# Pre-adding two of three vector components on VectorE in the first edge stage of a graph network

## The chip, the core and the metric

One core of a Trainium2 chip runs the kernel. TensorE (PE) multiplies matrices from SBUF into PSUM, VectorE (DVE) and GpSimd (POOL) work on elements, ScalarE (ACT) copies out of PSUM, and SyncE (SP) issues most DMAs. The engines run their own instruction lists and meet at semaphores. The metric is the device time of one execution in microseconds (us); lower is better.

## The reference, cut to what matters

Two message-passing layers run on a graph of 50,000 nodes and 25,000 edges. The change lies in the update of the first one. With `xs`, `xv` the 64 scalars and 32 vectors of the edge's own end, and `a0`, `a1` those of the message that reaches it:

```
u0 = einsum('nu,nv,uvw->nw', xs, a0, Wu_ss) * INV64 \
   + einsum('nui,nvi,uvw->nw', xv, a1, Wu_vv) * (INV_SQRT3 * INV32)
u1 = einsum('nu,nvi,uvw->nwi', xs, a1, Wu_sv) * INV_SQRT2048 \
   + einsum('nui,nv,uvw->nwi', xv, a0, Wu_vs) * INV_SQRT2048
```

In the second term of `u0` the weight `Wu_vv` does not depend on the component `i` of the vectors, so the three components' products may be added before the weight is applied.

## The kernel before, in words

The function `stage_edges0` walks 25,000 edges in 50 steps of 500 (four tiles of 125), so a row of 500 numbers is one quantity of 500 edges. Step `c` works on group `c`, writes group `c-1` out (`o`), prepares the message of group `c+1` (`n`) and fetches rows for group `c+2` (`n2`).

The sum over `u` and `v` for `u0` is made from *duos*: a tile of 128 partitions by 2 x 500, each partition a product of one `u` with one `v`. SP spreads the factors over 128 partitions by DMA (`e_x_s`, `e_a_s` for scalars, `e_x_v`, `e_a_v` for vectors, lines 711 to 760). DVE or POOL multiplies them into a duo (`pairs_scalar`, `pairs_vector`: lines 875 and 883 on DVE, 807 and 815 on POOL), and PE multiplies each duo by its weights into one PSUM bank, `ps_u` (`sum_duo`, line 1017). There are 16 scalar duos and 12 vector duos, four for each of three components. The strings `SS` and `VV` say which engine makes each (`D` or `P`); each engine has four buffers in rotation, and waits for PE before it writes one again (`duo_buffer`).

PE's step has two parts. The **first part** holds the 16 scalar duos, and between them the rows that go out (`out_rows`, `sum_tiles`) and the transposes of the next group (`turn`). The **second part** begins with `vector_weights` (line 1057) and has eight rounds `a`. In a round PE makes two weight tiles in PSUM (`ps_y`, three banks), DVE multiplies each by the three components (`weigh`, line 908, 128x1500), and PE sums that (`sum_vector`, line 1068). The vector duos are placed by `VV_AT`, two in each of rounds 0 to 5. Rounds 1 and 3 also hold the next group's message (lines 1038 to 1050), for which DVE first scales three tiles (`scale`, lines 890 to 892) and later reads `ps_m` (lines 896 and 900). All lists are written out in this order by hand; nothing reorders them.

POOL's step was: six scalar duos, targets, a scatter-add, the indices, then eight vector duos with scatters (line 830) and gathers (lines 797 and 799) between them.

Of the kernel before, what the change touches and what calls it, by code (L numbers as in the profile page):

```python
# [23 lines left out]
P = 125  # L24
# [12 lines left out]
TPG = 4  # L37
# [519 lines left out]
def stage_edges0(nc, T, W, sem, N, NT, DR):  # L557
# [12 lines left out]
    SS, VV = "PDDPDDPDDPDDPDPD", "PDPPDPPDPPDP"  # L570
# [3 lines left out]
    NB = {"D": 4, "P": 4}  # L574

# [4 lines left out]
    VV_AT = {a: (2 * a, 2 * a + 1) for a in range(6)}  # L580
# [24 lines left out]
    with ExitStack() as ctx:  # L605
# [3 lines left out]
        def pb(name):  # L609
# [12 lines left out]
        duo = {e: [sb(f"e0_duo{e}{k}", [128, 2, GE]) for k in range(NB[e])] for e in "DP"}  # L622
        prod = [sb(f"e0_prod{k}", [128, 3, GE]) for k in range(3)]
# [7 lines left out]
        ps_y = [pb(f"e0_ps_y{k}") for k in range(3)]  # L631
        ps_m, ps_u, ps_r = pb("e0_ps_m"), pb("e0_ps_u"), pb("e0_ps_r")
# [4 lines left out]
         zeroed, agg_cleared, stored, scalar_spread, vector_spread) = (  # L637
# [4 lines left out]
                "scalar_spread", "vector_spread"))  # L642
# [34 lines left out]
        with nc.Block() as block:  # L677
            @block.sync
            def _(sp):
# [106 lines left out]
            def _(pool):  # L786
# [46 lines left out]
                def step(o, c, n, n2):  # L833
                    if c:
                        for q in range(len(SS)):
                            if SS[q] == "P":
                                pairs_scalar(*c, q)
                    if o:
                        targets(*o)
                        scatter(*o, 0)  # L840
                    if n2:
                        indices(*n2)
                    j = 0
                    for q in range(len(VV)):
                        if VV[q] == "P":
                            if c:
                                pairs_vector(*c, q)
                            j += 1
                            if o and j in (2, 4, 6):
                                scatter(*o, j // 2)  # L850
                            if n2 and j in (3, 5):
                                gather(*n2, j // 2 - 1)
                    for j in range(2, TPG):
                        if n2:
                            gather(*n2, j)
# [7 lines left out]
            def _(dve):  # L863
# [14 lines left out]
                def pairs_vector(c, b, q):  # L878
                    if OF["D"][NS["D"]] == len(SS) + q:
                        dve.wait_ge(vector_spread, 288 * (c + 1))  # L880
                    out = duo_buffer(dve, c, len(SS) + q)
                    i, k, m = q // 4, q % 4 // 2, q % 2
                    nc.vector.tensor_tensor(out[:, :, :], bcast(x_v[:, i, k, :], 1, 2), a_v[:, i, 2 * m:2 * m + 2, :],  # L883
                                            ALU.mult).then_inc(made_d, 1)
# [9 lines left out]
                def turn_message(c, b):  # L894
                    dve.wait_ge(p1_made, c + 1)
                    nc.vector.tensor_tensor(turn_v[:, :], ps_m[0:VD, 0:GE], dirs[:, :], ALU.mult).then_inc(p1_used, 1)

                def add_message(c, b):
                    dve.wait_ge(p2_made, c + 1)
                    nc.vector.tensor_tensor(aT_v[:, :], ps_m[0:VD, 0:GE], turn_v[:, :], ALU.add).then_inc(msg_made, 1)  # L900

                def weigh(c, b, y):
# [3 lines left out]
                    a, w = y // 2, ps_y[y % 3][:, 0:GE]  # L906
# [3 lines left out]
                def step(o, c, n, n2):  # L910
# [8 lines left out]
                    for a in range(8):  # L919
# [75 lines left out]
            def _(pe):  # L995
# [7 lines left out]
                def sum_duo(c, b, q):  # L1003
# [4 lines left out]
                    pe.wait_ge(made[e], c * len(OF[e]) + OF[e].index(q) + 1)  # L1008
# [3 lines left out]
                    else:  # L1012
                        v = q - len(SS)
                        first = 32 + 4 * (v % 4 // 2) + 2 * (v % 2)
# [18 lines left out]
                def message(c, b):  # L1033
# [8 lines left out]
                    wait_for(pe, msg_made, c, NG)  # L1042
                    nc.tensor.matmul(ps_m[0:VD, 0:GE], ws[:, 2 * S0:2 * S0 + VD], hT_s[:, :], start=True,
                                     stop=True).then_inc(p1_made, 1)

                def message_rest(c, b):
                    pe.wait_ge(p1_used, c + 1)
                    wv = T["w_msg_v"]
                    nc.tensor.matmul(ps_m[0:VD, 0:GE], wv[:, S0:S0 + VD], far_v[:, :], start=True, stop=False)
                    nc.tensor.matmul(ps_m[0:VD, 0:GE], wv[:, S0 + VD:S0 + 2 * VD], hT_v[:, :], start=False,  # L1050
                                     stop=True).then_inc(p2_made, 1)

                def vector_weights(c, b, a):
# [42 lines left out]
                def step(o, c, n, n2):  # L1096
# [12 lines left out]
                    for a in range(8):  # L1109
# [707 lines left out]
```

## Time and profile before

| what | value |
|---|---|
| median of 3 runs | 5597.5 us (5586.79 to 5606.14) |
| the profiled execution | 5608.36 us, span 5606.6 us |
| the stretch from 600 to 4150 us, this stage | PE busy 3167.59 us, DVE 2522.09, POOL 2674.72 of 3550 us |
| granted TensorE clock there, DMA share | 0.95 of full speed, 0.64 |

### The profile page before, as it was taken

To read this page: it belongs to the slowest core of one execution; us is meant where nothing else is said; L and a number is where in the kernel's file an instruction comes from. 1 tells how busy PE (TensorE), PEld (TensorE's weight loads), DVE (VectorE), ACT (ScalarE), POOL (GpSimd) and SP (SyncE) were. 2 spreads that over 40 slices of the span, in tenths; PEclk is the share of its full clock that TensorE was granted. 3 is DMA by queue.
4 is the path that set the end of the run, shared out by engine and by line. 5 is a ranking of instruction groups with operands and counts; after the bars stand their busy time and mean duration, and the time that the engine had idled before them with its cause. 6 is when DMAs were issued, how large, how long until landed. Compare 5 with 4: busy or idle time off the path is not lost. (4 is left out here: it accounts for less than half of the span.)

```text
span 5606.6 us, 76843 instructions
## 1 busy us (share of the span) xinstructions
PE 4741.8 (85%) x23337; PEld 2180.6 (39%) x23337; DVE 3729.4 (67%) x5965; ACT 1495.7 (27%) x3216; POOL 3875.5 (69%) x2151
## 2 busy tenths in 40 slices
PE   4886888888888888888988888899857777776999
PEld 3663222222222222222222222222226666675666
DVE  4885767776677767776777777776654444454887
ACT  4553000000000000000000000000016666663776
POOL 1224777777777777777777777777657777774666
PEclk9887999999999999999999999999978777787999
DMA  6886656666666666666666666666533333335886
GB/s 189 290 291 199 168 147 157 160 159 162 161 163 151 162 162 163 164 163 161 159 162 163 164 163 158 160 153 158 140 75 60 62 62 61 60 54 176 308 308 234
DMA packets 620052, 897.80 MB, mean 160 GB/s; under 512 B 211382, under 2 KB 563297, under 8 KB 619966
## 3 DMA queue, kind: packets, MB, share of 16 engines
q1 hardware_dynamic: 402063, 809.96, 50.7%
q0 software_dynamic: 214400, 85.00, 10.5%
q10 hardware_dynamic: 3503, 1.79, 0.1%
q8 instruction: 42, 0.69, 0.1%
q14 instruction: 44, 0.36, 0.0%
HBM read 653.65 MB, written 241.31 MB: 160 GB/s over the span
## 5 line engine op out<-in xcount | busy, mean ns | idle before, releaser
L815 POOL TENSOR_TENSOR e_duoP<-e_x_v,e_a_v 128x1000 f32<-128x1000 f32 x400 | 1070.9, 2786 | 41.3 <-PE e_ps_u L1017 23.6
L807 POOL TENSOR_TENSOR e_duoP<-e_x_s,e_a_s 128x1000 f32<-128x1000 f32 x300 | 705.4, 2366 | 487.5 <-PE e_ps_u L1017 470.9
L1017 PE MATMUL e_ps_u<-e_duoD,t_w_pair 128*64 128x500 f32 x2800 | 793.4, 647 | 129.2 <-DVE e_duoD L875 129.2
L875 DVE TENSOR_TENSOR e_duoD<-e_x_s,e_a_s 128x1000 f32<-128x1000 f32 x500 | 729.5, 1501 | 188.0 <-PE e_ps_u L1017 180.0
L1017 PE MATMUL e_ps_u<-e_duoP,t_w_pair 128*64 128x500 f32 x2800 | 761.9, 636 | 11.8 <-POOL e_duoP L807 11.8
L908 DVE TENSOR_TENSOR e_prod<-e_ps_y,e_x_v 128x1500 f32<-128x1500 f32 x400 | 683.6, 1709 | 120.9 <-PE e_ps_r L1068 120.9
L830 POOL DMA_INDIRECT x<-e_total,e_put x200 | 505.8, 2529 | 279.2 <-issue 232.2
L908 DVE TENSOR_TENSOR e_prod<-e_ps_y,e_a_v 128x1500 f32<-128x1500 f32 x400 | 683.2, 1708 | 6.1 <-PE e_ps_y L1057 2.7
L1057 PE MATMUL e_ps_y<-e_sT,t_w_vec 64*128 64x500 f32 x1600 | 451.0, 641 | 225.3 <-DVE e_prod L908 225.3
L1068 PE MATMUL e_ps_r<-e_prod,t_sum_a 128*32 128x500 f32 x2400 | 407.0, 584 | 29.4 <-DVE e_prod L908 29.4
L1068 PE MATMUL e_ps_r<-e_prod,t_sum_x 128*32 128x500 f32 x2400 | 416.3, 596 | 0.0
L1017 PEld LDWEIGHTS e_ps_u<-e_duoD,t_w_pair 128*64 128x64 f32 x2800 | 172.9, 144 | 510.9 <-issue 270.9
L1228 POOL DMA_INDIRECT e_x1r<-x,e_starts x200 | 287.9, 1440 | 93.0 <-issue 46.7
L1258 DVE BATCH_NORM_STATS2 e_stat<-e_x1r 125x6 f32<-125x160 f32 x200 | 50.3, 314 | 443.8 <-DMA e_x1r<-x,e_starts 443.8
L1057 PEld LDWEIGHTS e_ps_y<-e_sT,t_w_vec 64*128 64x128 f32 x1600 | 121.6, 186 | 560.4 <-DVE e_prod L908 437.3
L961 ACT COPY e_sums<-e_ps_u 128x500 f32<-128x500 f32 x50 | 28.8, 576 | 1162.3 <-PE e_ps_u L1017 1162.3
L1017 PEld LDWEIGHTS e_ps_u<-e_duoP,t_w_pair 128*64 128x64 f32 x2800 | 171.9, 142 | 401.5 <-issue 297.8
L479 POOL TENSOR_TENSOR n_hit<-n_same,t_earlier 125x1000 f32<-125x1000 f32 x50 | 106.7, 2134 | 299.7 <-DVE n_same L431 299.7
L883 DVE TENSOR_TENSOR e_duoD<-e_x_v,e_a_v 128x1000 f32<-128x1000 f32 x200 | 305.5, 1527 | 1.1 <-PE e_ps_u L1017 1.1
L1506 PE MATMUL e_ps<-e_same,e_mid_s 125*96 125x125 f32 x400 | 113.8, 381 | 215.4 <-DVE e_hid L1298 215.4
L799 POOL DMA_INDIRECT e_rows<-h,e_ends x200 | 251.6, 1258 | 60.9 <-issue 58.5
L797 POOL DMA_INDIRECT e_rows<-h,e_ends x200 | 256.2, 1281 | 45.2 <-issue 43.3
(200 smaller groups left out, 8248.2 us busy)
## 6 DMA issues: line engine op xcount, KB each, us to landing
e_a_v<-a_v SPq DMA_DIRECT2D x600, 250.0 KB, 6.3
e_a_s<-a_s SPq DMA_DIRECT2D x400, 250.0 KB
e_x_v<-x_v SPq DMA_DIRECT2D x300, 250.0 KB, 4.9
e_x_s<-x_s SPq DMA_DIRECT2D x200, 250.0 KB
n_pre<-agg SPq DMA_DIRECT2D x49, 768.0 KB, 6.5
n_odd<-agg_odd SPq DMA_DIRECT2D x49, 768.0 KB, 7.5
agg<-e_zero SPq DMA_DIRECT2D x200, 187.5 KB, 6.4
agg_odd<-e_zero SPq DMA_DIRECT2D x200, 187.5 KB, 8.1
```

Source lines behind the costliest of these rows:

```text
L797: pool.indirect_dma_start(rows[b][:, j, 0, :], None, DR["h0"], bass.IndirectOffsetOnAxis(ends[b][:, 0, j:j + 1], 0)).then_inc(gathered[b], 16)
L799: pool.indirect_dma_start(rows[b][:, j, 1, :], None, DR["h0"], bass.IndirectOffsetOnAxis(ends[b][:, 1, j:j + 1], 0)).then_inc(gathered[b], 16)
L807: nc.gpsimd.tensor_tensor(out[:, :, :], bcast(x_s[:, k, :], 1, 2), a_s[:, 2 * m:2 * m + 2, :], ALU.mult).then_inc(made_p, 1)
L815: nc.gpsimd.tensor_tensor(out[:, :, :], bcast(x_v[:, i, k, :], 1, 2), a_v[:, i, 2 * m:2 * m + 2, :], ALU.mult).then_inc(made_p, 1)
L830: pool.indirect_dma_start(DR["x1"], bass.IndirectOffsetOnAxis(put[:, j:j + 1], 0), total[:, j, :], None, compute_op=ALU.add).then_inc(adde ...
L875: nc.vector.tensor_tensor(out[:, :, :], bcast(x_s[:, k, :], 1, 2), a_s[:, 2 * m:2 * m + 2, :], ALU.mult).then_inc(made_d, 1)
L883: nc.vector.tensor_tensor(out[:, :, :], bcast(x_v[:, i, k, :], 1, 2), a_v[:, i, 2 * m:2 * m + 2, :], ALU.mult).then_inc(made_d, 1)
L908: nc.vector.tensor_tensor(prod[y % 3][:, :, :], bcast(w, 1, 3), by, ALU.mult).then_inc(y_used, 1)
L1017: ins = nc.tensor.matmul(ps_u[half, 0:GE], T["w_pair"][:, first + n, :], x[:, n, :], start=(q == 0), stop=(q == len(BOTH) - 1))
L1057: nc.tensor.matmul(ps_y[y % 3][:, 0:GE], T["w_vec"][part, a, :], sT[b][part, :], start=True, stop=True).then_inc(y_made, 1)
L1068: ins = nc.tensor.matmul(ps_r[32 * i:32 * i + 32, 0:GE], w, prod[y % 3][:, i, :], start=(y == 0), stop=(y == 15))
L1228: pool.indirect_dma_start(x1r[b][:, j, :], None, DR["x1"], bass.IndirectOffsetOnAxis(starts[b][:, j:j + 1], 0)).then_inc(gathered[b], 16)
```

## The change

Of the three components of a vector product, POOL now makes component 0 into a new buffer (`e_early`, two of them) and component 2 as a duo of its own. DVE makes component 1 and adds POOL's component 0 to it in place (`join_pairs`); PE sums the result as one duo. So 8 vector duos remain of 12, one in each round, alternately from DVE and POOL. DVE has 12 scalar duos instead of 10; POOL's four come first in PE's order, and POOL makes them at the end of the step before. POOL's step begins with the indices and all eight gathers. The message's vector part moves from `ps_m` to the two ring banks, `ps_y` gets the free bank (four), and PE sums `weigh` 2a+1 one round later. In the diff, `pairs_vector` is POOL's and `join_pairs` DVE's.

```
-    SS, VV = "PDDPDDPDDPDDPDPD", "PDPPDPPDPPDP"
+    SS, VV = "PPPPDDDDDDDDDDDD", "DPDPDPDP"
-    VV_AT = {a: (2 * a, 2 * a + 1) for a in range(6)}
+    VV_AT = {a: (a,) for a in range(8)}
+        early = [sb(f"e0_early{k}", [128, 2, GE]) for k in range(2)]
-        ps_y = [pb(f"e0_ps_y{k}") for k in range(3)]
-        ps_m, ps_u, ps_r = pb("e0_ps_m"), pb("e0_ps_u"), pb("e0_ps_r")
+        ps_y = [pb(f"e0_ps_y{k}") for k in range(4)]
+        ps_u, ps_r = pb("e0_ps_u"), pb("e0_ps_r")
...
                 def pairs_vector(c, b, q):
+                    k, m, n = q // 4, q // 2 % 2, q // 2
+                    wait_for(pool, made_d, c * PER["D"] + n - 1 + (NS["D"] if n >= 2 else 0), MOST)
+                    nc.gpsimd.tensor_tensor(early[n % 2][:, :, :], bcast(x_v[:, 0, k, :], 1, 2),
+                                            a_v[:, 0, 2 * m:2 * m + 2, :], ALU.mult).then_inc(made_p, 1)
                     out = duo_buffer(pool, c, len(SS) + q)
...
+                def join_pairs(c, b, q):
+                    n = q // 2
+                    out = duo["D"][(NS["D"] + n) % NB["D"]]
+                    dve.wait_ge(own_made, 4 * c + n + 1)
+                    dve.wait_ge(made_p, c * PER["P"] + NS["P"] + 2 * n + 1)
+                    nc.vector.tensor_tensor(out[:, :, :], out[:, :, :], early[n % 2][:, :, :], ALU.add).then_inc(made_d, 1)
...
                             weigh(*c, 2 * a)
+                        for q in VV_AT.get(a, ()):
+                            if c and VV[q] == "D":
+                                join_pairs(*c, q)
+                        if c:
                             weigh(*c, 2 * a + 1)
...
-                    wait_for(pe, y_used, 16 * c + max(0, 2 * a - 1), MOST)
+                    wait_for(pe, y_used, 16 * c + 2 * a - 2, MOST)
...
                         if c:
+                            if a:
+                                sum_vector(*c, 2 * a - 1)
                             sum_vector(*c, 2 * a)
-                            sum_vector(*c, 2 * a + 1)
+                    if c:
+                        sum_vector(*c, 15)
```

DVE at the start of the second part, before (the three scaled tiles, then `e_duoD` from `e_x_v` is a vector duo, `e_prod` a `weigh`):

```order
L890 TENSOR_TENSOR e_far_s<-e_hT_s,e_dist 64x500 [waits e0_attr_loaded,e0_ring_freed]
L891 TENSOR_TENSOR e_far_v<-e_hT_v,e_dist 96x500
L892 TENSOR_TENSOR e_dir_v<-e_hT_v,e_dirs 96x500
L883 TENSOR_TENSOR e_duoD<-e_x_v,e_a_v 128x1000 [waits e0_duo_summed,e0_vector_spread]
L908 TENSOR_TENSOR e_prod<-e_ps_y,e_a_v 128x1500 [waits e0_y_summed,e0_y_made]
L908 TENSOR_TENSOR e_prod<-e_ps_y,e_x_v 128x1500 [waits e0_y_summed,e0_y_made]
L908 TENSOR_TENSOR e_prod<-e_ps_y,e_a_v 128x1500 [waits e0_y_summed,e0_y_made]
L908 TENSOR_TENSOR e_prod<-e_ps_y,e_x_v 128x1500 [waits e0_y_summed,e0_y_made]
L883 TENSOR_TENSOR e_duoD<-e_x_v,e_a_v 128x1000 [waits e0_duo_summed]
```

The same place of the changed kernel:

```order
L909 TENSOR_TENSOR e_far_s<-e_hT_s,e_dist 64x500 [waits e0_attr_loaded,e0_ring_freed]
L910 TENSOR_TENSOR e_far_v<-e_hT_v,e_dist 96x500
L911 TENSOR_TENSOR e_dir_v<-e_hT_v,e_dirs 96x500
L894 TENSOR_TENSOR e_duoD<-e_x_v,e_a_v 128x1000 [waits e0_duo_summed,e0_vector_spread]
L927 TENSOR_TENSOR e_prod<-e_ps_y,e_a_v 128x1500 [waits e0_y_summed,e0_y_made]
L903 TENSOR_TENSOR e_duoD<-e_duoD,e_early 128x1000 [waits e0_made_p,e0_own_made]
L927 TENSOR_TENSOR e_prod<-e_ps_y,e_x_v 128x1500 [waits e0_y_summed,e0_y_made]
L927 TENSOR_TENSOR e_prod<-e_ps_y,e_a_v 128x1500 [waits e0_y_summed,e0_y_made]
L927 TENSOR_TENSOR e_prod<-e_ps_y,e_x_v 128x1500 [waits e0_y_summed,e0_y_made]
L894 TENSOR_TENSOR e_duoD<-e_x_v,e_a_v 128x1000 [waits e0_duo_summed]
```

A join that waits for POOL now stands between two `weigh` instructions.

POOL from its scalar duos on, before:

```order
L807 TENSOR_TENSOR e_duoP<-e_x_s,e_a_s 128x1000 [waits e0_duo_summed,e0_scalar_spread]
L807 TENSOR_TENSOR e_duoP<-e_x_s,e_a_s 128x1000 [waits e0_duo_summed] x5
L822 COPY e_put<-t_put 125x4 [waits e0_added]
L830 DMA x<-e_total,e_put 50125x161 [waits e0_added,e0_put_copied,e0_ring_freed]
L792 COPY e_ends<-t_idx 125x8 [waits e0_ring_made,e0_vec_copied]
L815 TENSOR_TENSOR e_duoP<-e_x_v,e_a_v 128x1000 [waits e0_ends_copied,e0_duo_summed,e0_vector_spread]
```

The same place of the changed kernel:

```order
L819 TENSOR_TENSOR e_duoP<-e_x_s,e_a_s 128x1000 [waits e0_duo_summed,e0_scalar_spread]
L819 TENSOR_TENSOR e_duoP<-e_x_s,e_a_s 128x1000 [waits e0_duo_summed] x3
L804 COPY e_ends<-t_idx 125x8 [waits e0_ring_made,e0_vec_copied]
L809 DMA e_rows<-h,e_ends 125x160 [waits e0_ends_copied]
L811 DMA e_rows<-h,e_ends 125x160
L809 DMA e_rows<-h,e_ends 125x160
L811 DMA e_rows<-h,e_ends 125x160
L809 DMA e_rows<-h,e_ends 125x160
L811 DMA e_rows<-h,e_ends 125x160
L809 DMA e_rows<-h,e_ends 125x160
L811 DMA e_rows<-h,e_ends 125x160
L837 COPY e_put<-t_put 125x4 [waits e0_added]
```

Eight gathers now stand between POOL's scalar duos and the targets; after them come one scatter and the first `e_early`.

## Rows read from the trace of the kernel before

**Rows 1.** Instructions of line 961, once a step: min/median/max ns, first and last start.
```profile
L961 ACT COPY e_sums<-e_ps_u x50: 576/576/577, 617.1 to 4131.5; 128x500 f32<-128x500 f32 x50
```

**Rows 2.** Timeline, PE, one step: start, length, engine, line, count [idle before].
```profile
2014.92 1.11 PE L1057 MATMUL e_ps_y<-e_sT,t_w_vec 64*128 64x500 f32 x4
...
2018.55 1.11 PE L1057 MATMUL e_ps_y<-e_sT,t_w_vec 64*128 64x500 f32 x4 [2.53 <-DVE e_prod L908]
...
2026.10 1.05 PE L1038 MATMUL e_ps_ring<-e_far_s,t_w_msg_s 64*64 64x500 f32 x2
...
2029.90 1.04 PE L1068 MATMUL e_ps_r<-e_prod,t_sum_x 128*32 128x500 f32 x6
...
2050.63 1.06 PE L1017 MATMUL e_ps_u<-e_duoD,t_w_pair 128*64 128x500 f32 x4
2051.52 1.01 PE L1017 MATMUL e_ps_u<-e_duoP,t_w_pair 128*64 128x500 f32 x4
2052.46 1.04 PE L1068 MATMUL e_ps_r<-e_prod,t_sum_x 128*32 128x500 f32 x6
...
2059.78 1.06 PE L1017 MATMUL e_ps_u<-e_duoP,t_w_pair 128*64 128x500 f32 x4
...
2064.43 1.66 PE L1017 MATMUL e_ps_u<-e_duoD,t_w_pair 128*64 128x500 f32 x4 [2.16 <-DVE e_duoD L875]
...
2086.52 1.11 PE L1057 MATMUL e_ps_y<-e_sT,t_w_vec 64*128 64x500 f32 x4
```

**Rows 3.** Windows of 2 us: PE, PEld, DVE, ACT, POOL busy; clock; DMA; GB/s.
```profile
2016.50:2018.50 2.00, 0.00 (x0) 0.00 (x0) 2.00 (x3) 0.00 (x0) 2.00 (x1) 1.00 1.04 210
...
2062.50:2064.50 2.00, 0.07 (x2) 0.07 (x4) 2.00 (x2) 0.00 (x0) 0.81 (x1) 1.00 1.07 268
2064.50:2066.50 2.00, 2.00 (x7) 0.61 (x7) 2.00 (x2) 0.00 (x0) 0.00 (x0) 0.56 1.06 262
...
2070.50:2072.50 2.00, 2.00 (x12) 0.98 (x8) 0.91 (x1) 0.00 (x0) 2.00 (x2) 0.73 1.17 190
```

**Rows 4.** Groups of instructions, 700 to 3900 us: busy, mean ns | idle before.
```profile
L815 POOL TENSOR_TENSOR e_duoP<-e_x_v,e_a_v 128x1000 f32<-128x1000 f32 x358 | 960.1, 2785 | 19.9 <-POOL e_ends L792 14.5 <-PE e_ps_u L1017 3.1
...
L908 DVE TENSOR_TENSOR e_prod<-e_ps_y,e_x_v 128x1500 f32<-128x1500 f32 x355 | 606.7, 1709 | 100.8 <-PE e_ps_r L1068 100.8
L830 POOL DMA_INDIRECT x<-e_total,e_put x180 | 457.3, 2541 | 227.1 <-issue 220.0 <-ACT e_total L974 7.1
...
L883 DVE TENSOR_TENSOR e_duoD<-e_x_v,e_a_v 128x1000 f32<-128x1000 f32 x179 | 267.0, 1492 | 0.0
L797 POOL DMA_INDIRECT e_rows<-h,e_ends x178 | 227.4, 1277 | 38.3 <-issue 37.3 <-DMA e_a_s<-a_s 0.9
```

**Rows 5.** Line 883 over the whole span: min/median/max ns.
```profile
L883 DVE TENSOR_TENSOR e_duoD<-e_x_v,e_a_v x200: 1181/1186/5411, 578.1 to 4124.9; 128x1000 f32<-128x1000 f32 x100
```

**Rows 6.** Timeline, DVE, at the stage's start.
```profile
546.29 28.03 DVE L875 TENSOR_TENSOR e_duoD<-e_x_s,e_a_s 128x1000 f32<-128x1000 f32 x10 [7.65 <-DMA e_a_s<-a_s]
```

**Rows 7.** Timeline, POOL, at the stage's start and in a later step.
```profile
546.35 19.38 POOL L807 TENSOR_TENSOR e_duoP<-e_x_s,e_a_s 128x1000 f32<-128x1000 f32 x6 [15.51 <-DMA e_a_s<-a_s]
...
576.67 2.05 POOL L797 DMA_INDIRECT e_rows<-h,e_ends x1 [0.18 <-issue]
...
2104.28 2.33 POOL L815 TENSOR_TENSOR e_duoP<-e_x_v,e_a_v 128x1000 f32<-128x1000 f32 x1
```

**Rows 8.** Timeline, SP and DVE, end of one step and start of the next second part.
```profile
2047.93 1.81 SPq L749 DMA_DIRECT2D e_x_v<-x_v  x3
...
2068.55 0.32 SPq L687 DMA_DIRECT2D e_dist<-ea_t  x1
...
2085.50 0.68 DVE L890 TENSOR_TENSOR e_far_s<-e_hT_s,e_dist 64x500 f32<-64x500 f32 x1 [7.24 <-ACT e_hT_v L953]
...
2088.40 1.70 DVE L908 TENSOR_TENSOR e_prod<-e_ps_y,e_a_v 128x1500 f32<-128x1500 f32 x1
```

**Rows 9.** DMA issues, 2040 to 2090 us: count, KB each, us to landing.
```profile
e_dist<-ea_t SPq DMA_DIRECT2D x1, 187.5 KB, 7.5
```

More of the change, by code:

```diff
@@ L574, in stage_edges0, with made_at @@
     NB = {"D": 4, "P": 4}
+    PER = {"D": NS["D"] + 4, "P": NS["P"] + 8}
+    def made_at(e, q):
+        n = OF[e].index(q)
+        return n + 1 if e == "D" or n < NS["P"] else NS["P"] + 2 * (n - NS["P"]) + 2
     LEAD = {"out": -1, "turn": 1, "msg": 1}
@@ L599, in ring_bank, with vector_bank @@
         return ring_at(2 + b, kind, k) % 2
+    def vector_bank(c, b, rest):
+        return (ring_bank(c, b, "msg", 0) + 1 - rest) % 2
     ZW = N * AGW // NP // NT
@@ L833, in step @@
                 def step(o, c, n, n2):
[L834 to L837, printed above, removed]
+                    if n2:
+                        indices(*n2)
+                        for j in range(TPG):
+                            gather(*n2, j)
                     if o:
@@ L848, in step @@
                             j += 1
[L849 to L855, printed above, removed]
+                            if o and j < TPG:
+                                scatter(*o, j)
+                    for q in range(len(SS)):
+                        if n and SS[q] == "P":
+                            pairs_scalar(*n, q)
                 nc.gpsimd.memset(total[:, :, :], 0.0).then_inc(zeroed, 1)
@@ L881, in pairs_vector @@
                     out = duo_buffer(dve, c, len(SS) + q)
-                    i, k, m = q // 4, q % 4 // 2, q % 2
-                    nc.vector.tensor_tensor(out[:, :, :], bcast(x_v[:, i, k, :], 1, 2), a_v[:, i, 2 * m:2 * m + 2, :],
-                                            ALU.mult).then_inc(made_d, 1)
+                    k, m = q // 4, q // 2 % 2
+                    nc.vector.tensor_tensor(out[:, :, :], bcast(x_v[:, 1, k, :], 1, 2), a_v[:, 1, 2 * m:2 * m + 2, :],
+                                            ALU.mult).then_inc(own_made, 1)
+                def join_pairs(c, b, q):
[4 more added lines that the diff above has]
+                    nc.vector.tensor_tensor(out[:, :, :], out[:, :, :], early[n % 2][:, :, :], ALU.add).then_inc(made_d, 1)
                 def scale(c, b):
@@ L895, in turn_message @@
                     dve.wait_ge(p1_made, c + 1)
-                    nc.vector.tensor_tensor(turn_v[:, :], ps_m[0:VD, 0:GE], dirs[:, :], ALU.mult).then_inc(p1_used, 1)
+                    nc.vector.tensor_tensor(turn_v[:, :], ps_ring[vector_bank(c, b, 0)][0:VD, 0:GE], dirs[:, :], ALU.mult).then_inc(p1_used, 1)
                 def add_message(c, b):
                     dve.wait_ge(p2_made, c + 1)
-                    nc.vector.tensor_tensor(aT_v[:, :], ps_m[0:VD, 0:GE], turn_v[:, :], ALU.add).then_inc(msg_made, 1)
+                    nc.vector.tensor_tensor(aT_v[:, :], ps_ring[vector_bank(c, b, 1)][0:VD, 0:GE], turn_v[:, :], ALU.add).then_inc(msg_made, 1)
                 def weigh(c, b, y):
@@ L1007, in sum_duo @@
                         wait_for(pe, u_copied, c, NG)
-                    pe.wait_ge(made[e], c * len(OF[e]) + OF[e].index(q) + 1)
+                    pe.wait_ge(made[e], c * PER[e] + made_at(e, q))
                     x = duo[e][OF[e].index(q) % NB[e]]
@@ L1013, in sum_duo @@
                         v = q - len(SS)
-                        first = 32 + 4 * (v % 4 // 2) + 2 * (v % 2)
+                        first = 32 + 2 * (v // 2)
                     for n in range(2):
@@ L1040, in message @@
                     nc.tensor.matmul(x[S0:2 * S0, 0:GE], wv[:, 0:S0], dir_v[:, :], start=False, stop=True).then_inc(ring_made, 1)
-                    wait_for(pe, msg_made, c, NG)
-                    nc.tensor.matmul(ps_m[0:VD, 0:GE], ws[:, 2 * S0:2 * S0 + VD], hT_s[:, :], start=True,
+                    pe.wait_ge(ring_freed, ring_at(c, "msg", 0))
+                    nc.tensor.matmul(ps_ring[vector_bank(c, b, 0)][0:VD, 0:GE], ws[:, 2 * S0:2 * S0 + VD], hT_s[:, :], start=True,
                                      stop=True).then_inc(p1_made, 1)
```

31 lines of the change are left out of this document (16 added, 15 removed).

## The prediction

> **What bounds the kernel now.** I read the instructions of line 961 first, because they come once a step: from the first to the fiftieth start they give (4131.5 - 617.1) / 49 = 71.7 us per step [rows 1]. Fifty steps make 3586 us of the span, so one microsecond per step is worth 50 us of the whole. Then the timeline of PE in one step [rows 2]: the second part runs from 2014.92 to 2059.78, which is 44.9 us, and the first part from there to 2086.52, which is 26.7 us. The reader is to see that PE is near its limit but not always at it. In the second part it waits 2.5 us for DVE's first `weigh`. At 2064.43 it has waited 2.2 us for a scalar duo of DVE, and the windows of 2 us show what follows: in 2062.5 to 2064.5 PE was busy for 0.07 us, and then the granted clock is 0.56, 0.50 twice (two windows between, not shown) and 0.73, that is, the lower level of 1.2 GHz for 0.88/0.5 + 4 + 0.54 = 6.8 us or so [rows 3]. At half rate this loses 3.4 us. The wait of 2.5 us at 2016, after a stretch of steady work, left the clock at 2.4 GHz [rows 3]; so not every such wait costs it.
>
> **First part.** PE's work there is the same 16 scalar duos, outgoing rows and transposes. What goes is the waiting: POOL's four duos are made in the step before, and while PE sums them (0.9 us each, the spacing of 2050.63 and 2051.52 [rows 2]) and writes out rows, DVE makes its first. DVE has two more scalar duos (about 1.2 us each, the median of the same operation [rows 5]), covered by that lead; if the lead were gone they would cost 2 x (1.2 - 0.9) = 0.6 us. So I take 26.7 - 2.2 - 3.4 - 0.4 (a short wait on the first DVE duo, beside the large one) = 20.7 us.
>
> **Second part.** PE loses four duos here, 4 x 0.9 = 3.6 us, but DVE gets four joins, and each is now between a `weigh` and the duo that PE wants. I follow the chain from join to join, with 0.9 us for a duo or a sum (a sum starts 0.94 us after the duo at 2051.52), 1.1 for weights, 3.8 for the message (2026.10 to 2029.90 [rows 2]), 0.3 from the end of a sum to DVE, 1.7 for a `weigh` [rows 4], and 1.2 for a join, which I price as the product of the same size [rows 5].
> - Start to join 0: the first `weigh` starts 1.9 us into the part (2086.52 to 2088.40 [rows 2, 8]); 1.9 + 1.7 + 1.2 = 4.8.
> - To join 1: duo, sum, weights, POOL's duo, message, sum, then `weigh` and join: 0.9 + 0.9 + 1.1 + 0.9 + 3.8 + 0.9 + 0.3 + 1.7 + 1.2 = 11.7.
> - To join 2: duo, two sums, weights, duo, the rest of the message (half of 3.8), sum, `weigh`, join: 0.9 + 1.8 + 1.1 + 0.9 + 1.9 + 0.9 + 0.3 + 1.7 + 1.2 = 10.7.
> - To join 3: duo, sum, two `weigh`, a product, a `weigh`, the join: 0.9 + 0.9 + 0.3 + 3.4 + 1.2 + 1.7 + 1.2 = 9.6.
> - To the end: duo, a sum, two `weigh`, the last sum: 0.9 + 0.9 + 0.3 + 3.4 + 0.9 = 6.4.
>
> Together 43.2 us. PE idles about 3 us before join 0 and 1 to 2 us before the others.
>
> **What DVE and POOL take from each other.** At the stage's start both make duos without a pause: DVE needs 28.03 us for ten, POOL 19.38 for six [rows 6, 7], that is 2.8 and 3.2 each, where 1.2 [rows 5] and 2.33 [rows 7] are their lengths otherwise. So these two operations don't run side by side; they take turns. `weigh`, which reads PSUM, keeps 1.7 us in all its rows [rows 4]. In the second part DVE has four such instructions now and eight after (four products, four joins). From below: a product there took 1.49 us on average [rows 4] against 1.2 undisturbed [rows 5], so 0.3 each and 2.4 in all. From above: every one waits out a whole instruction of POOL, 8 x 2.3 = 18 us, which the average excludes. POOL makes eight vector products and about three scalar ones in that time, 11 x 2.33 = 26 of 47 us, so 55%, and a hit waits half of 2.3 us: 0.64 each, 5.1 in all. I take 4.5, nearer to this second value, since after POOL's last scatter its products stand back to back just where joins 2 and 3 fall.
>
> The Trainium skill has a rule for this (SBUF — State Buffer, the section on the ports and their lock): a DVE instruction with two SBUF inputs and a GpSimd instruction that reads SBUF exclude each other for a whole instruction, and whichever starts second is blocked. By the rule the term would be 5.1 us; by the row's average 2.4. The same section infers that a tensor-tensor of DVE leaves descriptor generation alone; a gather amid DVE's operations took 2.05 us against a mean of 1.28 [rows 4, 7], so here the measurement decides, and by the rule the step would be up to 1 us shorter.
>
> **POOL's new order.** The last scalar product waits for the last POOL duo, three sums (2.7 us) before the part ends, and takes 2.3; two small copies, about 2 together (an estimate: shorter than any product of POOL); eight gathers of 1.28 with 0.2 before each, 12; a scatter of 2.5; then the first `e_early`, 2.3 [rows 4, 7]. That is -2.7 + 2.3 + 2 + 12 + 2.5 + 2.3 = 18.4 us into the first part, and join 0 wants it at 20.7 + 3.6 = 24.3. With gathers of 2.05 us all through it is 24.6: just late. I take no cost here beyond the turns above; the bound is a rival.
>
> **The clock and a DMA.** The three waits before joins 0, 2 and 3 grow to 3 us or more with the turns. If one of them brings the clock down, it costs at most the 3.4 us of before, less in a part where DVE sets the pace. In its place may come the message's factors: SP sends them behind the vector spreads, 2047.93 to 2068.55, and they land 7.5 us later, 28.1 us after the first spread [rows 8, 9]. After the change the first spread waits for join 3, 6.4 us before the end of the step, and `scale` wants the factors 19.7 us into the first part: 26.1 us, so 2.0 late, where it had 9.4 us to spare (2085.50 [rows 8]). If the clock falls after join 3, that end comes later and the factors are in time; so the two don't add. I take 2.0 for both; the bounds are 0 and 2 x 3.4.
>
> **The sum.** 20.7 + 43.2 + 4.5 + 2.0 = 70.4 us a step instead of 71.7: 1.3 x 50 = 65 us off the profiled execution's 5608.4, or 5543. The median of the runs is 11 below that execution, so I forecast 5530. With the turns between 2.4 and 5.1 and the clock between 0 and 3.4 a step has 66.3 to 72.4; without their extremes coinciding I give the forecast's own case 5440 to 5580.
>
> **Rivals.**
> - *The waits go and nothing takes their place* (17 in 100): turns at 2.4 us, no fall of the clock, 20.7 + 43.2 + 2.4 = 66.3; 5.4 x 50 = 270, or 5330. For it: POOL has two products fewer in the first part, and the long waits of [rows 2] lie there. Against it: all four joins are on the chain, and POOL is most occupied then.
> - *What the first part gains, the second gives back* (15 in 100): the clock falls twice in a step, 2.0 becomes 3.4, and the step is 71.8: no change, 5590. For it: three waits of about the length of the one in [rows 2] that the fall followed. Against it: the wait at 2016 was as long and no fall followed [rows 3].
> - *POOL comes late* (25 in 100): with the gathers slowed by DVE's twelve products, the first `e_early` reaches its turn while DVE runs its three scales and the first product, 2.9 us without a gap (2085.50 to 2088.40 [rows 8]). It starts at 1.9 us of the second part, ends at 4.2, POOL's next product takes its turn, 2.3, and join 0 ends at 4.2 + 2.3 + 1.2 = 7.7 instead of 4.8. With turns at 5.1 the step is 70.4 + 2.9 + 0.6 = 73.9, 110 us more: 5710. It decides from gathers of about 2 us on. For it: the one gather of 2.05 us. Against it: DVE waits for PE between its products, and a gather may fit there.
>
> **How the numbers follow.** The forecast has 43 in 100. A difference under 0.3%, 17 us, can't be told from none here. Faster: most of the forecast (40), the first rival (17) and a little of the third, 0.60 together; same: the second rival with the forecast's edge, 0.16; slower: 0.24. The range of 5370 to 5670 leaves out the best part of the first rival and the worse half of the third.
>
> **What would show it.** Right: no wait of PE on a scalar duo, a first part near 21 us at 2.4 GHz; joins with a mean well over 1.2 us; PE waits of about 3 us before the duos of DVE in the second part. Wrong: joins near 1.2 us (the first rival); gathers near 2 us and DVE waiting for `e_early` (the third); low clock in two stretches of a step (the second); `scale` waiting for the factors by more than 2 us. If the first part stays over 24 us, the main step is wrong.

## The result, and the profile after

The changed kernel takes 5920.85 us (median of 4 runs, 5908.57 to 5934.09) where the kernel before takes 5599.51 (5586.79 to 5606.14): a ratio of 1.0574, 95% interval 1.0552 to 1.0596. I had forecast 5530, a gain of 1%. It is a loss of 5.7%.

The step period, from the instruction that answers to [rows 1] (in the changed kernel line 984; last two numbers: first and fiftieth start):

```profile
L984 ACT COPY e_sums<-e_ps_u x50: 576/576/578, 621.7 to 4452.9; 128x500 f32<-128x500 f32 x50
```

(4452.9 - 621.7) / 49 = 78.2 us instead of 71.7, and 70.4 were forecast. The missing 7.8 us times 50 are 390 us, the whole error. So the loss lies in this stage. PE in one step, as in [rows 2] (start, length, the wait before it in brackets):

```profile
2037.82 2.74 PE L1040 MATMUL e_ps_u<-e_duoP,t_w_pair 128*64 128x500 f32 x12
...
2058.37 1.95 PE L1084 MATMUL e_ps_y<-e_sT,t_w_vec 64*128 64x500 f32 x8
2067.62 1.93 PE L1040 MATMUL e_ps_u<-e_duoD,t_w_pair 128*64 128x500 f32 x4 [7.30 <-DVE e_duoD L903]
...
2083.22 1.06 PE L1040 MATMUL e_ps_u<-e_duoD,t_w_pair 128*64 128x500 f32 x4 [3.04 <-DVE e_duoD L903]
...
2094.54 1.06 PE L1040 MATMUL e_ps_u<-e_duoD,t_w_pair 128*64 128x500 f32 x4 [1.73 <-DVE e_duoD L903]
...
2105.69 1.93 PE L1040 MATMUL e_ps_u<-e_duoD,t_w_pair 128*64 128x500 f32 x4 [3.41 <-DVE e_duoD L903]
...
2113.86 1.48 PE L1040 MATMUL e_ps_u<-e_duoP,t_w_pair 128*64 128x500 f32 x6
```

The first part is 2058.37 - 2037.82 = 20.6 us, without a wait. The second is 55.5 us where it had 44.9, and every joined duo is waited for, the first by 7.3 us. (This step is a short one, 76.0 us; from the mean step the second part is 78.2 - 20.6 = 57.6.) The groups (mean ns after the busy time) that answer to [rows 4, 5]:

```profile
L886 DVE TENSOR_TENSOR e_duoD<-e_x_s,e_a_s 128x1000 f32<-128x1000 f32 x600 | 706.1, 1219 | 122.8 <-PE e_ps_u L1040 114.7 <-DMA e_a_s<-a_s 8.1
L894 DVE TENSOR_TENSOR e_duoD<-e_x_v,e_a_v 128x1000 f32<-128x1000 f32 x200 | 502.7, 2514 | 0.0
L903 DVE TENSOR_TENSOR e_duoD<-e_duoD,e_early 128x1000 f32<-128x1000 f32 x200 | 336.7, 1683 | 0.0
L909 DVE TENSOR_TENSOR e_far_s<-e_hT_s,e_dist 64x500 f32<-64x500 f32 x50 | 128.5, 2571 | 320.1 <-DMA e_dist<-ea_t 296.5 <-ACT e_hT_v L976 23.6
```

Against 1.18 undisturbed, and 0.67 for `far_s` (half the columns; [rows 8] show 0.68), DVE loses 4 x 1.33 = 5.3 us a step in products, 4 x 0.50 = 2.0 in joins and 1.9 in `far_s`: 9.2 us, where I had put 4.5. Before `far_s` DVE also stands idle 296.5 / 50 = 5.9 us a step in waits that the factors end. Both are seen in the timeline of that step, SP, ACT, DVE and POOL:

```profile
2049.10 0.32 SPq L699 DMA_DIRECT2D e_dist<-ea_t  x1
...
2056.65 0.57 ACT L976 COPY e_hT_v<-e_ps_ring 96x500 f32<-96x500 f32 x1 [0.98 <-PE e_ps_ring L1054]
...
2061.60 0.94 DVE L909 TENSOR_TENSOR e_far_s<-e_hT_s,e_dist 64x500 f32<-64x500 f32 x1 [7.39 <-DMA e_dist<-ea_t]
...
2073.14 6.71 DVE L894 TENSOR_TENSOR e_duoD<-e_x_v,e_a_v 128x1000 f32<-128x1000 f32 x1
...
2056.69 3.06 POOL L827 TENSOR_TENSOR e_early<-e_x_v,e_a_v 128x1000 f32<-128x1000 f32 x1
...
2072.18 1.99 POOL L845 DMA_INDIRECT x<-e_total,e_put  x1 [0.19 <-issue]
2073.44 3.07 POOL L827 TENSOR_TENSOR e_early<-e_x_v,e_a_v 128x1000 f32<-128x1000 f32 x1
2075.68 3.09 POOL L830 TENSOR_TENSOR e_duoP<-e_x_v,e_a_v 128x1000 f32<-128x1000 f32 x1
```

The factors, issued at 2049.10, are used 12.5 us later, where they landed after 7.5 [rows 9]. ACT's part of the input was there at 2057.22, so 4.3 of the 7.39 us are theirs alone. The DVE product that starts at 2073.14, while POOL is at a scatter, ends at 2079.85: 1.08 us after the second of the two POOL products behind that scatter (2075.68 + 3.09 = 2078.77). It has waited through both products, the first of which starts 0.30 us after it. The granted clock there (2 us each; after the five busy times: clock, DMA share, GB/s), to compare with [rows 3], and over the stage:

```profile
2062.00:2064.00 2.00, 0.00 (x0) 0.00 (x0) 2.00 (x4) 0.00 (x0) 0.12 (x1) 1.00 0.05 6
2064.00:2066.00 2.00, 0.00 (x0) 0.00 (x0) 2.00 (x2) 0.00 (x0) 2.00 (x2) 0.69 0.87 245
2066.00:2068.00 2.00, 0.38 (x2) 0.29 (x4) 2.00 (x3) 0.00 (x0) 2.00 (x2) 0.50 1.03 248
...
2106.00:2108.00 2.00, 2.00 (x7) 0.20 (x6) 1.26 (x1) 0.00 (x0) 0.00 (x0) 0.50 0.28 61
600.00:4150.00 3550.00, 2811.63 (x12476) 798.21 (x12470) 2869.81 (x1898) 310.26 (x540) 2368.23 (x1173) 0.89 0.60 146
```

Two stretches at 1.2 GHz in a step, behind the waits of 7.3 and 3.4 us; before there was one.

### The profile page after: what moved, and what is told of

It is laid out like the page before. It is cut to its first block and busy times, and to the rows that moved or that the text cites. A ratio compares the mean times of both kernels' runs of the same rounds, so it can differ in the third digit from the quotient of the medians.

```text
span 5924.3 us, 75665 instructions
## 1 busy us (share of the span) xinstructions
PE 4625.0 (78%) x22537; PEld 2094.1 (35%) x22537; DVE 4341.4 (73%) x6265; ACT 1496.6 (25%) x3216; POOL 3744.3 (63%) x2051
## 3 DMA queue, kind: packets, MB, share of 16 engines
q0 software_dynamic: 214400, 85.00, 10.2%
## 5 line engine op out<-in xcount | busy, mean ns | idle before, releaser
L1040 PE MATMUL e_ps_u<-e_duoD,t_w_pair 128*64 128x500 f32 x3200 | 888.6, 658 | 808.9 <-DVE e_duoD L903 806.5
L819 POOL TENSOR_TENSOR e_duoP<-e_x_s,e_a_s 128x1000 f32<-128x1000 f32 x200 | 493.2, 2476 | 863.2 <-PE e_ps_u L1040 672.4
L827 POOL TENSOR_TENSOR e_early<-e_x_v,e_a_v 128x1000 f32<-128x1000 f32 x200 | 596.2, 2981 | 132.8 <-DVE e_duoD L903 132.8
L830 POOL TENSOR_TENSOR e_duoP<-e_x_v,e_a_v 128x1000 f32<-128x1000 f32 x200 | 546.4, 2732 | 0.0
L894 DVE TENSOR_TENSOR e_duoD<-e_x_v,e_a_v 128x1000 f32<-128x1000 f32 x200 | 502.7, 2514 | 0.0
L1095 PE MATMUL e_ps_r<-e_prod,t_sum_x 128*32 128x500 f32 x2400 | 486.3, 688 | 0.0
L1040 PE MATMUL e_ps_u<-e_duoP,t_w_pair 128*64 128x500 f32 x1600 | 409.1, 611 | 16.1 <-POOL e_duoP L819 16.1
L809 POOL DMA_INDIRECT e_rows<-h,e_ends x200 | 327.4, 1637 | 96.1 <-issue 69.3
L909 DVE TENSOR_TENSOR e_far_s<-e_hT_s,e_dist 64x500 f32<-64x500 f32 x50 | 128.5, 2571 | 320.1 <-DMA e_dist<-ea_t 296.5
L811 POOL DMA_INDIRECT e_rows<-h,e_ends x200 | 323.3, 1617 | 61.0 <-issue 61.0
L903 DVE TENSOR_TENSOR e_duoD<-e_duoD,e_early 128x1000 f32<-128x1000 f32 x200 | 336.7, 1683 | 0.0
```

The costliest lines, as they stand in the source:

```text
L809: pool.indirect_dma_start(rows[b][:, j, 0, :], None, DR["h0"], bass.IndirectOffsetOnAxis(ends[b][:, 0, j:j + 1], 0)).then_inc(gathered[b], 16)
L819: nc.gpsimd.tensor_tensor(out[:, :, :], bcast(x_s[:, k, :], 1, 2), a_s[:, 2 * m:2 * m + 2, :], ALU.mult).then_inc(made_p, 1)
L827: nc.gpsimd.tensor_tensor(early[n % 2][:, :, :], bcast(x_v[:, 0, k, :], 1, 2), a_v[:, 0, 2 * m:2 * m + 2, :], ALU.mult).then_inc(made_p, 1)
L830: nc.gpsimd.tensor_tensor(out[:, :, :], bcast(x_v[:, 2, k, :], 1, 2), a_v[:, 2, 2 * m:2 * m + 2, :], ALU.mult).then_inc(made_p, 1)
L894: nc.vector.tensor_tensor(out[:, :, :], bcast(x_v[:, 1, k, :], 1, 2), a_v[:, 1, 2 * m:2 * m + 2, :], ALU.mult).then_inc(own_made, 1)
L903: nc.vector.tensor_tensor(out[:, :, :], out[:, :, :], early[n % 2][:, :, :], ALU.add).then_inc(made_d, 1)
```

## The experiments

Theory A: the late factors make the loss. Theory B: the turns of DVE and POOL do. Step periods are taken as above; ratios are to the kernel before on the same chip (three chips: e1 to e4, e5 to e8, e9 to e11).

**e1_factors_early.** SP sends the factors ahead of the vector spreads:

```
-                    if n:
-                        attributes(*n)
...
                         store_a_v(*n)
+                    if n2:
+                        attributes(*n2)
+                    if n:
                         spread_x_v(*n, 0)
```

> The changed kernel, with the message's factors (dirs, dist) sent before the vector spreads instead of behind them and the clears. Theory A (the factors come 4.3 us late in every step, and that is a large part of the loss): scale waits for ACT alone, no DMA wait on e_far_s; the wait of PE before join 0 falls from 7.3 to about 3 us, a step from 78.2 to 73.5 to 74.5 us, 5690 to 5740 us in all. Theory B (DVE and POOL taking turns sets the second part; the wait for the factors fills a time in which PE would wait anyway): the DMA wait goes too, but the step stays above 77 us, 5860 us or more.

5903.25 us, ratio 1.0528 (1.0498 to 1.0558), a step of 77.9: nearly nothing. The wait for the factors is gone, but the same instruction, early now, is held for 5.0 us more than its 0.67 (1.9 before the edit) by the two POOL products behind a scatter:

```profile
L910 DVE TENSOR_TENSOR e_far_s<-e_hT_s,e_dist 64x500 f32<-64x500 f32 x50 | 283.3, 5667 | 171.2 <-ACT e_hT_v L977 171.2
```

Theory A alone falls. The factors hid a wait behind them.

**e2_pool_writes_only.** POOL's eight vector products only write, so components 0 and 2 are left out of the result:

```
-                    nc.gpsimd.tensor_tensor(early[n % 2][:, :, :], ...
+                    nc.gpsimd.memset(early[n % 2][:, :, :], 0.0).then_inc(made_p, 1)
```

> The changed kernel, with POOL's eight vector products of a step replaced by a fill with zero of the same tiles: POOL then reads no SBUF there; the products of components 0 and 2 are left out of the computation. Theory B (the two engines' turns): DVE's products and joins in the second part fall from 2.5 and 1.7 us to 1.2, far_s from 2.6 to 0.7, together 9 us a step, of which 6 to 8 are on the chain: 70 to 72 us a step, 5500 to 5620 us. Theory A alone: the lengths fall, but the factors stay 4 us late and the step stays above 75 us, 5760 or more.

5621.39 us, ratio 1.0039 (1.0022 to 1.0057), a step of 71.9. DVE's product has a mean of 1.58 us and the join 1.37:

```profile
L894 DVE TENSOR_TENSOR e_duoD<-e_x_v,e_a_v 128x1000 f32<-128x1000 f32 x200 | 316.5, 1583 | 0.0
L903 DVE TENSOR_TENSOR e_duoD<-e_duoD,e_early 128x1000 f32<-128x1000 f32 x200 | 273.6, 1368 | 0.0
```

6.3 us of the step came from POOL's products, as theory B has it. (A memset of POOL is also shorter, 1.64 us against 2.7 to 3.0, so POOL is early too; this run alone doesn't part the two.)

**e3_scalars_only.** The kernel before with the new scalar duos (`SS = "PPPPDDDDDDDDDDDD"`) and POOL's new order, gathers first; no joins, 12 vector duos.

> The kernel before, with the scalar part of the change alone: POOL makes four scalar duos for the next step at the end of a step, DVE twelve, gathers first in POOL's step; twelve vector duos, no joins. If the joins and their turns are what costs (A and B agree here): the first part takes 20.6 us instead of 26.7, the second 45 to 48, a step 66 to 69 us, 5320 to 5470 us. If the new order of POOL (gathers first, scalars last) is what costs: 72 us or more, 5600 or more.

5736.03 us, ratio 1.025 (1.0227 to 1.0273), a step of 74.4. This half, which I had counted as the gain, loses by itself. POOL's vector products stand in pairs behind scatters:

```profile
2041.49 5.97 DVE L886 TENSOR_TENSOR e_far_s<-e_hT_s,e_dist 64x500 f32<-64x500 f32 x1
...
2040.00 2.34 POOL L830 DMA_INDIRECT x<-e_total,e_put  x1 [0.62 <-issue]
2041.61 5.30 POOL L815 TENSOR_TENSOR e_duoP<-e_x_v,e_a_v 128x1000 f32<-128x1000 f32 x2
```

DVE's 0.67 us of work takes 5.97, until both are through. In the kernel before a transfer stood behind six of the eight vector products.

**e4_joins_only.** The changed kernel's vector part with the scalar duos and the order of POOL of before (`SS = "PDDPDDPDDPDDPDPD"`).

> The changed kernel, with the scalar duos and POOL's order as in the kernel before: joins alone. If the joins cost: the second part is 50 to 55 us as in the changed kernel without late factors, the first part about 26, a step 76 to 80, 5800 to 6000 us. If the joins are harmless and the order costs: below 5600 us, since PE sums four duos less.

6089.73 us, ratio 1.0862 (1.0832 to 1.0891), a step of 81.8. The joins alone cost more than the whole change. The scalar duo of DVE has a mean of 1.98 us and the product 2.46:

```profile
L890 DVE TENSOR_TENSOR e_duoD<-e_x_s,e_a_s 128x1000 f32<-128x1000 f32 x500 | 965.2, 1981 | 70.3 <-PE e_ps_u L1044 61.0 <-DMA e_a_s<-a_s 9.2
L898 DVE TENSOR_TENSOR e_duoD<-e_x_v,e_a_v 128x1000 f32<-128x1000 f32 x200 | 492.7, 2464 | 1.4 <-PE e_ps_u L1044 1.4
```

From here two forms of theory B: C, the gapless rows of POOL products cost it; D, any overlap with a POOL product costs alike.

**e5_products_apart.** One gather in front of each vector product, instead of all eight at the start; the scalar products stay last:

```
-                        for j in range(TPG):
-                            gather(*n2, j)
...
+                            if n2:
+                                gather(*n2, 2 * j)
                             if c:
-                                pairs_vector(*c, q)
+                                pairs_vector(*c, q, n2)
...
                                             a_v[:, 0, 2 * m:2 * m + 2, :], ALU.mult).then_inc(made_p, 1)
+                    if n2:
+                        gather(*n2, 2 * n + 1)
                     out = duo_buffer(pool, c, len(SS) + q)
```

(`gather` is one transfer now, not two.)

> The change as it is, but POOL's step is ordered anew: the two index copies and the first scatter first, then for each of the four vector duos a gather, the component-0 product, a gather, the component-2 product, a scatter; the four scalar products of the next step still last. So one indirect transfer stands between any two vector products. Theory C (what costs is that two products of POOL stand directly behind one another behind a scatter, so that a DVE operation with two SBUF inputs waits out both): DVE's vector product falls from a mean of 2.54 us to 1.6 or less, the join from 1.67 to 1.3, far_s from 2.76 to 1.5; the step goes from 78.2 to 72 to 75 us, 5600 to 5760 us in all. Theory D (any overlap with a product of POOL costs the same, wherever it stands, and the rest is chain and clock): product and join together stay near 4.2 us, the step at 77 to 79, 5850 or more.

5883.24 us, ratio 1.0512 (1.0486 to 1.0538), where C wanted under 5760. The row had not gone, it had moved: the last vector product and three scalar products now stood together.

```profile
2008.35 5.85 DVE L896 TENSOR_TENSOR e_duoD<-e_x_v,e_a_v 128x1000 f32<-128x1000 f32 x1
...
2004.02 2.33 POOL L830 TENSOR_TENSOR e_duoP<-e_x_v,e_a_v 128x1000 f32<-128x1000 f32 x1
2006.31 6.83 POOL L817 TENSOR_TENSOR e_duoP<-e_x_s,e_a_s 128x1000 f32<-128x1000 f32 x3
```

DVE's product ends 1.06 us behind the third of them. The mean of the four products rose to 3.42 us, the join's fell to 1.43. So C's price was missed, but the row that C blames was still there: the run tells nothing against C, nor for it.

**e6_apart_factors_early.** The same with the edit of e1.

> As the run with the products apart, and the message's factors are sent ahead of the vector spreads instead of behind them. With the factors early alone the scale instruction waited 5.8 us for a run of two products of POOL instead of for the factors. Theory C: with the run of two gone, the scale starts when its inputs are there, the step is 70 to 73 us, 5500 to 5650 us in all, 50 to 150 less than with the products apart alone. Theory D: the wait of the scale for POOL stays, 5830 or more, no more than 30 less than with the products apart alone.

5860.02 us, ratio 1.0453 (1.0433 to 1.0472): as D has it in the time. But `far_s`, with no pair of products in front of it, is back at 0.72 us (5.67 in e1), as C has it. The product's mean is 3.58.

**e7_writes_only_factors_early.** e1 and e2 together; components 0 and 2 are left out of the result.

> As the run in which POOL's eight vector products only write (components 0 and 2 left out of the output), and the factors are sent early. Both suspected costs are gone, the turns on the vector products and the late factors; what is left is the chain of the second part and the clock. If the chain was priced rightly (63.9 us a step without turns, clock and late factors): 67 to 70 us a step with the scalar products' turns, 5350 to 5520 us in all. If the chain itself is longer than I worked it out, or the low clock comes from it and not from the turns: over 71.5 us a step, 5590 or more, the same as the kernel before.

5419.08 us, ratio 0.9669 (0.9651 to 0.9686), a step of 68.0:

```profile
L985 ACT COPY e_sums<-e_ps_u x50: 575/578/579, 623.6 to 3957.1; 128x500 f32<-128x500 f32 x50
```

Its groups of products and joins, and PE's longest wait in a step:

```profile
L895 DVE TENSOR_TENSOR e_duoD<-e_x_v,e_a_v 128x1000 f32<-128x1000 f32 x200 | 322.0, 1610 | 0.0
L904 DVE TENSOR_TENSOR e_duoD<-e_duoD,e_early 128x1000 f32<-128x1000 f32 x200 | 243.3, 1216 | 0.0
```

```profile
2049.80 1.94 PE L1041 MATMUL e_ps_u<-e_duoD,t_w_pair 128*64 128x500 f32 x4 [3.42 <-DVE e_duoD L904]
```

The chain was priced rightly. In the rows below, from the start of a second part (2079.62), join 0 ends after 4.7 us and join 1 11.8 after that; in the step before, join 2 ends 10.7 after join 1, join 3 11.2 after that, and the next step begins 9.3 after join 3 (2059.07):

```profile
2026.68 1.19 DVE L904 TENSOR_TENSOR e_duoD<-e_duoD,e_early 128x1000 f32<-128x1000 f32 x1
...
2037.40 1.19 DVE L904 TENSOR_TENSOR e_duoD<-e_duoD,e_early 128x1000 f32<-128x1000 f32 x1
...
2044.07 2.95 DVE L895 TENSOR_TENSOR e_duoD<-e_x_v,e_a_v 128x1000 f32<-128x1000 f32 x1
...
2048.57 1.18 DVE L904 TENSOR_TENSOR e_duoD<-e_duoD,e_early 128x1000 f32<-128x1000 f32 x1
...
2083.12 1.18 DVE L904 TENSOR_TENSOR e_duoD<-e_duoD,e_early 128x1000 f32<-128x1000 f32 x1
...
2094.95 1.19 DVE L904 TENSOR_TENSOR e_duoD<-e_duoD,e_early 128x1000 f32<-128x1000 f32 x1
...
2059.07 2.74 PE L1041 MATMUL e_ps_u<-e_duoP,t_w_pair 128*64 128x500 f32 x12
...
2079.62 1.95 PE L1085 MATMUL e_ps_y<-e_sT,t_w_vec 64*128 64x500 f32 x8
```

Against e2 the early factors are worth 3.9 us a step, against 0.3 with the products in place. Behind the wait of 3.42 us, for the fourth joined duo, the clock still falls: 0.50 from 2050 to 2054.

**e8_scalars_apart.** e3 with one gather in front of each vector product:

```
+                            if n2:
+                                gather(*n2, j)
                             if c:
                                 pairs_vector(*c, q)
```

> The kernel before with four scalar duos of POOL (made a step early) and twelve of DVE, its vector duos unchanged, and POOL's gathers single, one in front of each of its eight vector products, a scatter behind every second one. Against the run with the scalar part alone (5736 us), where the vector products stood in pairs behind scatters with all gathers ahead of them. Theory C: DVE's scalar duos and far_s fall back from means of 1.7 and 2.9 us to 1.3 and 1.5, and the first part's gain shows: 5400 to 5590 us, faster than the kernel before. Theory D: 5690 us or more.

5610.62 us, ratio 1.0013 (0.9991 to 1.0035): 125 less than e3, no gain on before; C wanted at most 5590, D at least 5690, so neither has it. As in e5 the last vector product of DVE met the row at the step's end; the mean is 2.99 us.

**e9_no_runs.** e6, with four gathers moved to that row:

```
-                            if n2:
-                                gather(*n2, 2 * j)
...
+                    for q in range(4):
+                        gather(*n2, 4 + q)
+                        pairs_scalar(*n, q)
```

> As the run with the products apart and the factors early; only four of POOL's gathers move, from in front of the component-0 products to in front of the four scalar products at the end of its step. So no product of POOL stands directly behind another. In the run before, DVE's fourth vector product waited in 44 of 50 steps through the last vector product and three scalar products of POOL (a mean of 3.58 us for all four products, a step of 77.0 us). Theory C, in its narrower form (a DVE operation with two SBUF inputs gets in behind a product of POOL where a transfer follows it, and waits out a row of products that stand without a gap): the vector product falls to a mean of 2.2 us or less, no wait of over 5 us is left, the step is 71 to 73.5 us, 5570 to 5700 us in all. Theory D (the overlap itself costs, wherever the products stand): product 3.2 or more, within 30 us of the run before, 5830 or more.

5727.79 us, ratio 1.0208 (1.0178 to 1.0237), a step of 74.1: 132 us less than e6 by moving four gathers (137 by the two ratios, since the chips differ). C's mechanism holds; its price was too hopeful, by 28 us at its upper bound. The product fell from 3.58 to 2.31 us, where C wanted 2.2 or less; the join and `far_s` took a part back, since now they meet single products:

```profile
L897 DVE TENSOR_TENSOR e_duoD<-e_x_v,e_a_v 128x1000 f32<-128x1000 f32 x200 | 462.9, 2314 | 0.0
L906 DVE TENSOR_TENSOR e_duoD<-e_duoD,e_early 128x1000 f32<-128x1000 f32 x200 | 360.7, 1804 | 0.0
L912 DVE TENSOR_TENSOR e_far_s<-e_hT_s,e_dist 64x500 f32<-64x500 f32 x50 | 107.4, 2148 | 68.5 <-ACT e_hT_v L979 68.5
```

**e10_no_runs_ahead.** e9 with the first pair of vector products ahead of the first scatter:

```
-                        scatter(*o, 0)
...
-                            if o and m < TPG:
-                                scatter(*o, m)
+                            if o and m <= TPG:
+                                scatter(*o, m - 1)
```

> As the run without adjacent products, and the first pair of vector products (components 0 and 2) with the gather between them stands ahead of the step's first scatter instead of behind it, where POOL waited 10 us for the outgoing rows. In the runs before one of DVE's scalar products waited 3.0 us once a step for that scatter or gather and the product behind it, at the end of the first part where PE wants it. Theory C: that wait moves to where DVE has slack, 1 to 3 us a step less than the run without adjacent products, 5430 to 5620 us in all. Theory D: no difference of more than 30 us.

5737.20 us, ratio 1.0217 (1.0192 to 1.0243): no difference, as D had it; C wanted at most 5620. `far_s` fell to 1.31 us, the product rose to 2.45 and `e_dir_v` is at 1.37; the wait went from one to the others.

**e11_scalars_no_runs.** e8 with this order of POOL's step (V vector product, G gather, s scatter, S scalar product):

```
+                    for what in "V G V G V s V G V s V G V s V G S s S G S G S G".split():
```

> The kernel before with four scalar duos of POOL made a step early and twelve of DVE, vector duos unchanged (no joins), and in POOL's step a gather or a scatter between any two of its twelve products, the first three vector products ahead of the first scatter. Against the run with a gather in front of each vector product (5611 us, a step of 72.1 us), where DVE's last vector product waited through the last vector product and three scalar products of POOL (7.2 us a step in waits on vector products, 3.4 on scalar ones). Theory C: these waits fall to about 3 and 1.5 us, the step to 66 to 69 us, 5300 to 5450 us in all, faster than the kernel before. Theory D: 5560 or more.

5530.94 us, ratio 0.9853 (0.9828 to 0.9878), a step of 70.1: faster than both kernels, but between what C priced (at most 5450) and D (at least 5560). DVE's vector product is almost undisturbed; what is left of the waits sits mostly on scalar duos, and on `far_s` (2.11 us):

```profile
L875 DVE TENSOR_TENSOR e_duoD<-e_x_s,e_a_s 128x1000 f32<-128x1000 f32 x600 | 936.7, 1616 | 105.2 <-PE e_ps_u L1017 99.1 <-DMA e_a_s<-a_s 6.1
L883 DVE TENSOR_TENSOR e_duoD<-e_x_v,e_a_v 128x1000 f32<-128x1000 f32 x200 | 245.7, 1229 | 0.0
```

## Why the prediction was wrong

- *First part, 20.7 us.* Right: 20.6, at 2.4 GHz, no wait on a scalar duo.
- *Chain of the second part, 43.2.* Right in its legs. In e7 they are 4.7, 11.8, 10.7, 11.2 and 9.3 us; 4.8, 11.7, 10.7, 9.6 and 6.4 were forecast. Of the fourth, 1.8 is a held product; the 2.9 too many of the last are an estimate of what the low clock in it costs. In e7, where little else is left, the step is 68.0; less 20.6 for the first part and, by its groups, 4 x (1.61 - 1.18) + 4 x (1.22 - 1.18) = 1.9 of turns, 45.5 remain, 2.3 more than 43.2, with one fall of the clock in them that the 43.2 did not hold. So of the changed kernel's 57.6 us, 14.4 over the chain where I had added 6.5, 10.2 are the turns and the factors together (e7), 1.9 the turns left in e7 and 2.3 this rest.
- *Turns, 4.5 (up to 5.1).* This step failed: 9.2. I had taken POOL's share of the time times half a product, as if a DVE instruction waited at most for the one product that it meets. I had even written that products would stand back to back where joins 2 and 3 fall, and priced them as single. A DVE instruction with two inputs in SBUF that meets the products of a gapless row behind a transfer waits until that row is through (6.71 and 5.97 us for two products, 5.85 for three above). At the stage's start, from which I took it that they take turns, the two do alternate [rows 6, 7]; behind a transfer they mostly did not. Counted over all thirteen traces, of the held DVE instructions that met a product with another directly behind it: in rows directly behind a transfer 460 of 510 were held to the row's end (44 of the other 50 are joins of e4), and in rows that POOL began from idle 231 of 231 got in behind the product that they met. The upper bound of 18 us that I had dismissed held the true value.
- *Clock or factors, 2.0, "the two don't add".* This failed too. Both came: the factors were used 12.5 us after their issue, not 7.5, 4.3 us late instead of 2.0, and the clock fell twice, the sign that I had named for the second rival. With the products as they are the factors cost little of their own (e1, 0.3 us a step), since POOL's products held the same instruction; with the products out of the way they cost 3.9 (e2 to e7). So removing either alone gives 0.3 or 6.3 us and both together 10.2: two waits on one chain, of which the later one counts. (In the prediction's sum for the low clock of before, the last term should read 0.54/0.5; the 6.8 us are right.)
- *POOL comes late*, the rival on the losing side: its first `e_early` ends at 2056.69 + 3.06 = 2059.75, 21.9 us after the step's start; 18.4 were forecast, with gathers of 1.28 us, and join 0 was to want it at 24.3. It was not late, and join 0 itself came later. The loss came by a rival that I had not set up: the turns at twice their price.
- *The change's two halves.* The scalar half, well ordered, gains 1.5% (e11). The joins lose: e10, the nearest to e11 that has them, is 206 us slower (its message banks and factors differ as well). Each puts two DVE instructions that compete with POOL on the path PE waits for, and saves PE one duo of 0.9 us.

The Trainium skill (SBUF — State Buffer, "Summary: rules for kernel authors") says that of a DVE instruction with two SBUF inputs and a GpSimd one that reads SBUF the second to issue blocks until the first finishes. The runs agree that it blocks, and in e2, where POOL's vector products don't read, most of the wait was gone; but in rows behind a transfer the wait did not end with the first: it held through two (6.71) and through three (5.85).

Left open: why a row behind a transfer keeps DVE out to its end and one begun from idle does not, and how the 10.2 us split between clock and waits; no run here held the clock fixed.

## What to carry to other kernels

Price an instruction that competes with POOL by the gapless row of POOL products that it meets, above all where the row stands behind a transfer, and not by POOL's share of the time; read the row from the timeline. Then order POOL so that each product is followed by a transfer: moving four gathers was worth 132 us here, with nothing else changed. When a late transfer and a blocked engine meet at one instruction, take both away before calling either harmless.

## What the runs showed of the hardware

Transfers that POOL issues take part in this on one side only. Three rows of e9, DVE's join and two gathers:

```profile
2031.45 2.95 DVE L906 TENSOR_TENSOR e_duoD<-e_duoD,e_early 128x1000 f32<-128x1000 f32 x1
...
2014.78 1.25 POOL L810 DMA_INDIRECT e_rows<-h,e_ends  x1 [0.19 <-issue]
...
2033.51 1.99 POOL L810 DMA_INDIRECT e_rows<-h,e_ends  x1 [0.18 <-issue]
```

The gather at 2014.78 met no such DVE instruction; the one at 2033.51 ends 1.10 us after the join has ended (2034.40). So a gather waits for DVE. DVE does not wait for a gather: in the changed kernel a scalar duo that starts 1.16 us into a gather of 1.98 takes 1.20, like one alone:

```profile
2051.48 1.20 DVE L886 TENSOR_TENSOR e_duoD<-e_x_s,e_a_s 128x1000 f32<-128x1000 f32 x1 [0.26 <-PE e_ps_u L1040]
...
2050.32 1.98 POOL L809 DMA_INDIRECT e_rows<-h,e_ends  x1 [0.30 <-issue]
```

In that trace 436 of DVE's operations with two SBUF inputs start during a gather or scatter with no product directly behind it, and none takes over 0.15 us longer than alone; what holds DVE is the product behind a transfer.
